# Two-layer transformer with routed experts: the chosen experts' outputs summed by adding DMA transfers in the tail

### Which function is being tuned?

```python
def _L1_ffn_ref(x, Wr, rb, W1, W2, W3, Ws1, Ws2, Ws3):
    SCALE = 1.0 / float(np.sqrt(D))
    logits = jnp.einsum('bsd,de->bse', x, Wr) * SCALE
    _, idx = jax.lax.top_k(logits + rb, K)                      # K = 2
    gathered = jnp.take_along_axis(logits, idx, axis=-1)
    w = jax.nn.softmax(gathered, axis=-1)
    w_full = jnp.sum(jax.nn.one_hot(idx, E, dtype=x.dtype) * w[..., None], axis=-2)
    h = jnp.einsum('bsd,edh->bseh', x, W1) * jax.nn.silu(jnp.einsum('bsd,edh->bseh', x, W3))
    expert_out = jnp.einsum('bseh,ehd->bsed', h, W2)
    out = jnp.einsum('bsed,bse->bsd', expert_out, w_full)
    hs = jnp.einsum('bsd,dh->bsh', x, Ws1) * jax.nn.silu(jnp.einsum('bsd,dh->bsh', x, Ws3))
    out = out + jnp.einsum('bsh,hd->bsd', hs, Ws2)
    return out

x = L0_attn_x
...
xn = _layernorm(x, axis=-1)
s = _L1_attn_ref(xn, L1_attn_W_Q, L1_attn_W_K, L1_attn_W_V)
g = _silu(_L1_ffn_ref(xn, L1_ffn_Wr, L1_ffn_rb, L1_ffn_W1, L1_ffn_W2, L1_ffn_W3, L1_ffn_Ws1, L1_ffn_Ws2, L1_ffn_Ws3))
x = x + s * g
return x
```

### What does the change do?

POOL issues, behind its last scatter, sixteen direct DMAs with an add: for each group the first choice's rows from `tok1` onto `f.shared` in SBUF, and, once that one has landed, the second choice's. The second transfer of a group is issued behind the first of the next group. SP's loads of the tail, DVE's sums and TensorE's identity products are gone; SiLU waits for both transfers of its group. The semaphores and buffers of the loads go with them.

```diff
@@ second @@
-    top_in = [again() for r in range(TOPS)]
+    top_in = [again() for g in range(NG)]
...
-    def load_top(sp, g):
-        r = g % TOPS
-        if g - TOPS < WHOLE:
-            wait_if(sp, s["added"], g - TOPS + 1)
-        else:
-            wait_if(sp, s["mixed"], g - TOPS - WHOLE + 1)
-        for n in range(2):
-            of = D["tok1"][n * B * S:(n + 1) * B * S, :].rearrange("(p t) d -> p t d", p=P)
-            sp.dma_start(top[r][:, n, :, :], of[:, GT * g:GT * (g + 1), :]
-                         ).then_inc(top_in[r], 16)
...
@@ sync @@
-        for r in range(ahead):
-            sp.wait_ge(sent[r], landed_all(ORDER1, ahead, r))
-        for g in range(NG):
-            load_top(sp, g)
...
@@ gpsimd @@
+        def add_choice(g, n):
+            of = D["tok1"][n * B * S:(n + 1) * B * S, :].rearrange("(p t) d -> p t d", p=P)
+            pool.dma_start(f.shared[:, GT * g:GT * (g + 1), :], of[:, GT * g:GT * (g + 1), :], accum_op=ALU.add
+                           ).then_inc(top_in[g], 16)
...
         for i in range(tiles):
             send_out(i)
+        for r in range(ahead):
+            pool.wait_ge(sent[r], landed_all(ORDER1, ahead, r))
+        pool.wait_ge(ms["y_ok"], SHARED0)
+        for g in range(NG):
+            wait_if(pool, s["sh_y"], SHARED // NG * (g + 1) - SHARED0)
+            add_choice(g, 0)
+            if g:
+                pool.wait_ge(top_in[g - 1], 16)
+                add_choice(g - 1, 1)
+        pool.wait_ge(top_in[NG - 1], 16)
+        add_choice(NG - 1, 1)
...
@@ tensor @@
-        for g in range(WHOLE, NG):
-            mix(pe, g)
...
@@ gate_group @@
-        if g < WHOLE:
-            act.wait_ge(s["added"], g + 1)
-            act.activation(f.shared[:, of, :], f.shared[:, of, :], ACT.Silu).then_inc(s["gate_ok"], 1)
-        else:
-            act.wait_ge(s["mixed"], g - WHOLE + 1)
-            act.activation(f.shared[:, of, :].rearrange("p t d -> p (t d)"), p_mix[g % 2][:], ACT.Silu
-                           ).then_inc(s["gate_ok"], 1)
+        act.wait_ge(top_in[g], 32)
+        act.activation(f.shared[:, of, :], f.shared[:, of, :], ACT.Silu).then_inc(s["gate_ok"], 1)
...
@@ vector @@
-            if late[-1] - WHOLE <= i < late[-1]:
-                add_both(dve, i - late[-1] + WHOLE)
-        for g in range(WHOLE, NG):
-            finish(dve, g - WHOLE)
-            join(dve, g)
-        for g in range(NG - WHOLE, NG):
+        for g in range(NG):
             finish(dve, g)
```

More of the change, by code:

```diff
@@ L34 @@
 LATE = 5
-WHOLE = 2
 LEAD = 8
@@ L38 @@
 BY_POOL = tuple(g for g in range(NG) if g not in BY_DVE)
-TOPS = 4
 LN_EPS = 1e-5
@@ L518, in first_half @@
         m.prob_t = [over_prob[:, 2 * S * (2 + u):2 * S * (3 + u)].rearrange("p (t k) -> p t k", t=2) for u in range(2)]
-        m.top = [one.rearrange("p (n t d) -> p n t d", n=2, t=GT) for one in
-                 (high[1][:].rearrange("p a s -> p (a s)"), high[2][:].rearrange("p a s -> p (a s)"), over_va[0], over_va[1])]
         m.neg_max, m.total1, m.rden = sb("neg_max", [P, 2]), sb("total1", [P, 2]), [sb(f"h_rden{u}", [P, 2]) for u in range(2)]
@@ L1494, in second @@
     along, across, qk, v, prob, decayed, prob_t = m.along, m.across, m.qk, m.v, m.prob, m.decayed, m.prob_t
-    neg_max, total, rden, top = m.neg_max, m.total1, m.rden, m.top
+    neg_max, total, rden = m.neg_max, m.total1, m.rden
     bank, ms = m.bank, m.s
@@ L1498, in second @@
     p_v, p_a, p_b, p_s, p_p, p_o = bank[0], bank[1], bank[2], bank[3:5], bank[5:7], bank[7]
-    p_mix = [bank[0], bank[7]]
     s = {n: again() for n in (
@@ L1505, in second @@
         "decayed_ok", "p_turned", "p_turned_ok", "summed", "rden_ok", "s_ok",
-        "first_added", "added", "joined", "mixed", "gate_ok", "dve_prod", "dve_x")}
+        "gate_ok", "dve_prod", "dve_x")}
     s["out_done"] = sem("h1_out_done")
@@ L1739, in attend @@
         weigh(pe, hi)
[L1741 to L1752, removed]
     def tensor(pe):
@@ L1928, in invert_total @@
         dve.reciprocal(rden[b % 2][:], total[:]).then_inc(s["rden_ok"], 1)
[L1930 to L1943, removed]
     def finish(dve, g):
```

### Where does the old version spend its time?

The page is one execution under the profiler, slowest core; times in us unless marked ns, Lnnn a source line. Parts: engine busy times, 40 slices in busy tenths (PEclk is TensorE's granted clock), DMA queues, the critical chain, the costliest instruction groups (busy, mean ns, idle before and its releaser), DMA issues.

```text
span 660.8 us, 15192 instructions
## 1 busy us (share of the span) xinstructions
PE 602.2 (91%) x4762; PEld 496.5 (75%) x4762; DVE 445.6 (67%) x1839; ACT 370.7 (56%) x905; POOL 425.6 (64%) x484
## 2 busy tenths in 40 slices
PE   7987999999999999999999269788999799999996
PEld 4765677777777777689888258777999699999972
DVE  6489877888877778637887394956777244434458
ACT  6654788888888878763334275523555533333322
POOL 8365568868888888826776492467777146666620
PEclk9967999999999999999999755999999799999999
DMA  8534645445554455537778410062111258888357
GB/s 262 160 98 150 203 144 162 149 145 172 166 157 150 156 159 161 184 93 219 235 236 246 144 48 1 1 210 85 55 60 54 72 159 236 263 251 261 100 174 228
DMA packets 67998, 102.57 MB, mean 155 GB/s; under 512 B 9328, under 2 KB 45680, under 8 KB 67920
## 3 DMA queue, kind: packets, MB, share of 16 engines
q1 hardware_dynamic: 58016, 76.81, 39.8%
q0 software_dynamic: 7168, 16.40, 7.0%
q10 hardware_dynamic: 2736, 8.41, 3.2%
HBM read 68.40 MB, written 33.18 MB: 154 GB/s over the span
## 4 chain that ended last, share of the span: by engine, by line
PE 69%; DVE 16%; DMA 5%; issue 3%; POOL 3%; ACT 3%; SPq 0%; DVEq 0%; ACTq 0%; POOLq 0%
PE a_p_s L1655 7%; PE a_p_s L1678 4%; PE a_p_s L704 4%; DMA a_stacks<-parts 4%; PE a_p_o L732 4%; PE a_p_t L717 4%; PE a_p_t L719 3%; PE a_p_t L718 3%; PE a_p_t L1718 3%; PE a_p_misc L1667 2%; PE a_p_qk L1667 2%; PE a_p_t L1655 2%; PE a_p_s L795 2%; PE a_p_o L736 2%; PE a_p_t L810 2%
## 5 line engine op out<-in xcount | busy, mean ns | idle before, releaser
L1054 DVE CUSTOM_DVE_ANT_0 a_high<-a_p_s,f_shared 128x256 f32<-128x256 f32 x168 | 70.5, 420 | 31.5 <-PE a_p_s L705 31.1
L1575 POOL DMA_INDIRECT tok<-a_e_ws,a_stacks x64 | 61.9, 968 | 45.8 <-DVE a_e_ws L1899 33.0
L1350 POOL TENSOR_TENSOR a_high<-a_high,a_top 128x768 f32<-128x768 f32 x42 | 61.8, 1470 | 34.3 <-DVE a_top L1054 34.0
L962 ACT ACTIVATE a_prob_more<-a_p_t 128x384 f32<-128x384 f32 x128 | 63.1, 495 | 30.4 <-PE a_p_t L719 28.7
L704 PE MATMUL a_p_s<-a_stacks 72*128 72x256 bf16 x256 | 72.4, 284 | 8.4 <-DVE a_top L1054 6.2
L1568 POOL DMA_INDIRECT slots<-k_xn,k_pos x64 | 64.9, 1014 | 22.4 <-issue 18.6
L1891 DVE TENSOR_TENSOR a_e_ws<-a_p_s,a_e_ws 128x512 f32<-128x512 f32 (+1 forms) x39 | 25.1, 644 | 65.2 <-ACT a_e_ws L1797 65.2
L1393 POOL DMA_INDIRECT tok<-a_fill,a_e_ids x39 | 38.9, 998 | 30.0 <-DVE a_fill L1281 18.9
L705 PE MATMUL a_p_s<-a_stacks 72*128 72x128 bf16 x256 | 57.0, 223 | 0.0
L1655 PE MATMUL a_p_s<-a_fill,a_stacks 128*128 128x256 f32 (+1 forms) x236 | 54.5, 368 | 0.0
L1350 POOL TENSOR_TENSOR f_cos_sin<-f_cos_sin,a_top 128x768 f32<-128x768 f32 x22 | 32.3, 1469 | 29.7 <-DVE a_top L1054 29.5
(11 more groups left out here) (335 smaller groups left out, 1841.7 us busy)
## 6 DMA issues: line engine op xcount, KB each, us to landing
a_stacks<-parts SPq DMA_DIRECT2D x64, 288.0 KB
a_stacks<-in_W SPq DMA_DIRECT2D x39, 384.0 KB, 3.9
a_e_ws<-in_W SPq DMA_DIRECT2D x23, 514.0 KB
slots<-a_fill ACTq DMA_DIRECT2D x19, 432.0 KB, 2.5
parts<-a_part SPq DMA_DIRECT2D x32, 192.0 KB, 2.5
a_stacks<-slots SPq DMA_DIRECT2D x29, 144.0 KB, 3.2
a_fill<-slots SPq DMA_DIRECT2D x19, 144.0 KB, 2.4
k_x<-in_x SPq DMA_DIRECT2D x8, 256.0 KB, 4.5
```

The lines of the kernel that those rows point to most:

```text
L962: act.activation(prob[m % 2][x], p_t[n % 2][:, 0:S + P], ACT.Exp, scale=-1.0).then_inc(s["prob_ok"], 1)
L1054: dve.tensor_tensor_reduce(out=out[:, x, :], in0=p_s[n % banks][:, cols], in1=bias_q[:, h, at], scale=-1.0, scalar=3.0e38, op0=ALU.add, op ...
L1350: pool.tensor_tensor(arg[:, 0:subtracted, :], arg[:, 0:subtracted, :], top[r][:, t, 0:subtracted].unsqueeze(2).to_broadcast([P, subtracted ...
L1575: pool.indirect_dma_start(D["tok1"], bass.IndirectOffsetOnAxis(ap=x_in[r][:, k, P:P + 1].bitcast(I32), axis=0), y_out[r][:, k, :], None).t ...
```

### How long did it take before?

| what | us |
|---|---|
| time, median of 3 runs | 665.19 |
| the three runs | 661.58, 665.2, 665.19 |
| profiled execution, from its first to its last instruction | 660.8 |
| last scatter landed, first load of the tail issued | 635.13 |
| last addition of the residual starts | 657.56 |

### Faster or slower?

Change in run time: +1.9%.

The changed kernel takes 674.38 us (median of four runs, 670.02 to 676.45) against 663.67 us for the kernel before (median of four, 661.58 to 665.2). The ratio is 1.0186, with a 95% interval of 1.0132 to 1.024: slower, by 10.7 us between the two medians and some 12 us by the ratio. The time lies inside the range of the prediction, 3.9 us above its forecast, and in the direction to which it gave the highest chance.

The account below looks back on a forecast made before the run. The chain of adding transfers was to bound the tail: seven groups of 2.5 us from 635.3, two landings to 661.6, end at 666.2, 5.4 us later than before. Forecast 670.5 us, range 658 to 684.

Parts of the forecast that it names:

- the new limit: Tail after the last scatter: the chain of adding transfers replaces TensorE as the end's limit, ending 5.4 us later.
- one term: Adding transfers of the tail: 4.4 us from issue to landing, estimated from plain loads of 3.8 us.
- The reading of what had paced the old tail: Old tail's mix: identity products on TensorE paced one group every 1.94 us, with DVE having no idle time either.
- The rule for the pace itself: POOL's queue in the tail: two groups every landing plus 0.6 us of issue, so 2.5 us a group.
- the last two landings: Last group of the tail: two adding transfers land in series, taking the chain from 652.8 to 661.6 us.
- its forecast of 31 us: Whole tail: from the first group at 635.3 to the last gate, sum and store at 666.2 us.
- the 5.4 us: End of the tail: at 666.2 us, 5.4 us later than the 660.8 of the kernel before.
- the tail's floor: DVE in the tail: four operations of 0.42 us, about 1.4 us a group with starts; alone it would end at 657.0.
- The prediction's way to a faster kernel: Tail's adds cost no more than plain transfers, landing near 3.0 us: about 2 us earlier, 663 us; over 1% faster: 0.13.

Follow-up runs that it names:

- a second profile: The changed kernel run once more with no edit, to see how far its tail repeats: 673.64 us, ratio 1.0145 to the kernel before.

### Why was the prediction right?

The prediction was that TensorE's products would go, that a chain of adding DMA transfers would become the limit, and that the end would come some 5 us later, 670.5 us in all. It came out slower, at 674.38 us and a ratio of 1.0186 (1.0132 to 1.024). The direction and the new limit, the chain of adding transfers, held; one term was too small, and it made the loss twice as large as forecast. The reading of what had paced the old tail was not confirmed.

**The main cause.** The two choices are now added to the shared rows in SBUF by sixteen transfers of 256 KB each, and a packet that adds takes twice as long on a DMA engine as a plain one does: 193 ns against 91 ns for packets of 2 KB, in the mean. With the sixteen transfers freed of every wait for each other, adding packets were under way on the engines 97 to 99% of the time and moved only 156 to 178 GB/s (187 to 159 ns for a packet), against 291 GB/s for the plain loads of the kernel before; even so the last transfer landed only 28.2 us after the first was issued, when the whole old tail had taken 25.7. The tail from the landing of the last scatter to the end grew from 25.7 to 39.0 us. With the add taken off the same transfers it was 31.1 us, so 7.9 of the 13.3 us go with the adding. With each transfer cut to half its bytes, at the same number of issues and waits, it was 30.2 us.

**The step that was mis-sized.** I took 4.4 us from the issue to the landing of an adding transfer, estimated from plain loads that took 3.8 us; the other half of those loads took 4.4 us already, without an add. It was 5.8 us in the median (6.0 in a second profile). I had allowed for a read of the destination, but priced it as a small addition to one transfer, where the mean packet time doubled. With the add taken off, the same chain had landings of 4.0 us. Issuing one on POOL took 0.93 us, not the 0.61 of a plain one. The rule for the pace itself was right: two groups for every landing plus issue gives (5.8 + 0.93) / 2 = 3.4 us a group, and from the first issue at 632.60 to that of the last group's first choice, near 655.7, the trace has 3.3. I had put 2.5. Seven groups make some 6 us of difference, and the last two landings took 11.0 us where I had 8.8: together that is the 8 us by which the tail exceeded its forecast of 31 us.

**Luck in the number.** The tail was 8.1 us longer than forecast, and the time only 3.9 us above its forecast. Two things that have nothing to do with the mechanism made up for most of it: the profiled execution reached its tail 2.7 us earlier than I had assumed, and I added the 5.4 us, which I had worked out on the trace of the 661.58 us run, to a median 3.6 us above it.

**The order of the two choices.** The second choice of a group waits for the first to land, which I had as part of the chain. Without it the tail was 33.3 us instead of 39.0, so it costs up to 5.7 us. The two prices, 7.9 and 5.7, each taken with the other cause in place, need not add up. Even the chain of plain transfers needed 5.4 us more than the kernel before: there SP loads both choices of a group at once, into buffers of their own.

**What was removed.** I put the tail's floor at about 1.4 us a group on DVE. With all transfers left out DVE made a group in 1.34 us, and the stretch from the last scatter to the end shrank by 4.2 us, from 28.4 to 24.2. The whole kernel became only 0.5% faster (ratio 0.9951, 0.9907 to 0.9994). The prediction's step that identity products on TensorE paced the old tail, a group every 1.94 us, is not borne out: DVE's sum, product and addition took 0.60, 0.67 and 0.67 us of each group without a gap, which is the same 1.94 us, and without the sum 1.34 remain, as measured. The six sums of 0.60 us make 3.6 of the 4.2 us that were saved; no run took out the products alone. Either way it was far below the 18.2 us that the adding transfers put into the tail.

**The rivals.** The prediction's way to a faster kernel was that adding costs the DMA engines nothing beyond a plain transfer. Even when that was made true, by taking the add off, the kernel stayed slower than before (ratio 1.0109, 1.0065 to 1.0152), at a landing of 4.0 us and not the 3.0 that I had given this case. That the output's stores hold the adds back was tested too: held until all adds had landed, they brought the last landing from 34.1 to 32.3 us behind the first issue. They are a side cost. With the adds freed of their order, they moved 156 GB/s before the first store and 178 with the stores beside them.

What stays open: how much of the 1.4 us between my landing time and the measured one is longer packets and how much is queueing behind other transfers. A chain with neither the add nor the order was not tried. Nor does any view show what a DMA engine does during an adding packet: the shares of two queues can sum to more than 100% (112.7% in one stretch), so packet time is not time in which an engine is closed to others.

The Trainium skill, page "DMA: Bandwidth & Descriptors", section "Anatomy of one DMA — SWDGE (gpsimd) path", fits a transfer issued by GpSimd as 2.0 us plus its bytes over 436 GB/s, which for 256 KB is an estimate of 2.6 us. The shortest landing of a plain transfer of that size issued by POOL here was 3.1 us, and the median with others in flight 4.0; the shortest of an adding one was 4.1. So every landing of this size measured here lies above that estimate.

### What carries over to other kernels?

An adding DMA is not a free sum: before moving sums from an engine into transfers, divide their bytes by the rate that adds reached here, 156 to 178 GB/s, and ask whether the stretch has that time, since here the vector and tensor work that they replaced was worth 4.2 us and their price was 18.2 us. Here two adds onto the same rows ran in series, which cost up to 5.7 us over eight groups; loads into separate buffers have no such order. Where the time ahead of the change varies from one execution to the next, measure from an event inside the trace: the stretch behind the last scatter repeated within 0.1 us in two profiles of one kernel, while the times of single runs spread over 6 us.

### What did the runs show of the hardware?

- A plain transfer issued by POOL took as little packet time as one issued by SP (50 and 51 ns for a KB), in fewer and larger packets (439 packets for 1.46 MB, against 876 for 1.60 MB).
- An adding transfer of 256 KB took POOL 0.93 us to issue and went out in packets of 2 KB; a plain one took 0.54 us. With half the bytes the issue was no shorter (0.87 us at the least, 1.10 in the median).
- The packet time of an add grows with the bytes: 105 ns for packets of 1 KB, 159 to 193 ns for 2 KB.
- Adds without waits moved 156 GB/s alone in one stretch, and 178 GB/s in a later one with stores of 32 GB/s beside them; the shares of the two queues then summed to 112.7%.
